# Running maxima of the edges: one row of 1024 edges per head, against chunks of 128 edges on 128 partitions

### What is the reference?

```python
left = jnp.einsum('eht,et->eh', el[src], mask)
right = jnp.einsum('eht,et->eh', er[dst], mask)
em_e = jnp.einsum('eht,et->eh', em, mask)
e = (left + right + em_e) / 3.0
e = jnp.where(e > 0, e, NEG_SLOPE * e)
e_max = jax.ops.segment_max(e, dst, num_segments=N)
e_exp = jnp.exp(e - e_max[dst])
e_sum = jax.ops.segment_sum(e_exp, dst, num_segments=N)
a = e_exp / e_sum[dst]
msg = feat_src[src] * a[:, :, None]
rst = jax.ops.segment_sum(msg, dst, num_segments=N)
```

### Which lines change?

The logits are laid out with the chunk as the innermost index, so that one turn of a 128 x 128 block puts each (visit, head, chunk) on its own partition, with its 128 edges along the free axis; one turn takes the maxima back. Each chunk is scanned forward and backward by itself. The first and last 32 columns are turned in 32 x 32 blocks, which puts the chunks of one head side by side; two scans over those give what the chunks before and after bring along, one more block turn puts these carries on the chunks' partitions, and two joins add them. The tables of penalties for this (448 values per chunk) are built in the node phase on VectorE, stored once and loaded per visit to 64 partitions; before, 1025 penalties went to 8 partitions. The core of the diff:

```diff
@@ node phase, VectorE
+            own = d_ext[:, 1:TN + 1].rearrange("p (r n) -> p r n", n=P)
             def short_dst():
-                dve.tensor_copy(d16[:, :], d_lin[:, :]).then_inc(derived, 1)
+                dve.tensor_copy(d16[:, :], d_ext[:, 1:TN + 1]).then_inc(derived, 1)
             def run_starts():
-                dve.tensor_tensor(starts[:, :], d_lin[:, :], dp_lin[:, :], ALU.not_equal).then_inc(step, 1)
+                dve.tensor_tensor(tabs[:, :, START], own, d_ext[:, 0:TN].rearrange("p (r n) -> p r n", n=P),
+                                  ALU.not_equal).then_inc(tabled, 1)
+            def apart_before():
+                dve.tensor_tensor(tabs[:, :, CUM], own, d_ext[:, 0:TN:P].unsqueeze(2).broadcast_to([TP, TR, P]),
+                                  ALU.not_equal).then_inc(tabled, 1)
+                dve.wait_ge(tabled, 2)
+                dve.memset(tabs[:, 0:TR:C, CUM], 1.0).then_inc(tabled, 1)
+            def apart_after():
+                dve.tensor_tensor(tabs[:, :, CUMB], own, d_ext[:, P + 1:TN + 2:P].unsqueeze(2).broadcast_to([TP, TR, P]),
+                                  ALU.not_equal).then_inc(tabled, 1)
+                dve.wait_ge(tabled, 4)
+                dve.memset(tabs[:, C - 1:TR:C, CUMB], 1.0).then_inc(tabled, 1)
+            def chunk_rows():
+                dve.wait_ge(tabled, 5)
+                for g in range(2):
+                    rows = slice(g * C, g * C + C)
+                    for to, of in ((NEXT, P - 1), (BACK, 2 * P)):
+                        dve.tensor_copy(tabs[:, rows, to:to + Q].rearrange("p c (a n) -> p c a n", n=C),
+                                        tabs[:, rows, of].unsqueeze(1).unsqueeze(1).broadcast_to([TP, C, Q // C, C])) \
+                            .then_inc(tabled, 1)
             def penalties():
-                dve.wait_ge(step, 8)
-                dve.tensor_scalar(pen[:, :], starts[:, :], NEG, None, ALU.mult).then_inc(derived, 1)
+                dve.wait_ge(tabled, 9)
+                dve.tensor_scalar(tabs[:, :, :], tabs[:, :, :], NEG, None, ALU.mult).then_inc(derived, 1)
-                  at={14: edge_tables, 16: short_dst, 18: run_starts, 20: penalties, 27: visit_rows, ...
+                  at={14: edge_tables, 16: short_dst, 18: run_starts, 20: apart_before, 22: apart_after, 24: chunk_rows,
+                      26: penalties, 27: visit_rows, ...
@@ edge phase, loads
-                sp.dma_start(penr[H * j:H * j + H, s, :], scr["pen"][row_of(g * GE, GE + 1)].rearrange("(a n) -> a n", a=1)
-                             .broadcast_to([H, GE + 1])).then_inc(in_[s], 16)
+                sp.dma_start(tabr[C * H * j:C * H * (j + 1), s, :],
+                             scr["tabs"][row_of(g), :, :].broadcast_to([H, C, TB])).then_inc(in_[s], 16)
@@ edge phase, VectorE
             def scans(k, s):
+                crossed = k * JOINED_BEFORE
                 dve.wait_ge(eT_ps, k + 1)
-                dve.tensor_tensor_scan(ps_e[0:2 * H, 0:GE], penr[:, s, 0:GE], ps_e[0:2 * H, 0:GE], NEG,
+                dve.tensor_tensor_scan(ps_e[:, 1, :], tabr[:, s, P:2 * P], ps_e[:, 0, :], NEG,
                                        ALU.add, ALU.max).then_inc(runf_ok, 1)
+                dve.wait_ge(runf_ok, k + 1)
+                dve.tensor_tensor_scan(ps_e[:, 2, ::-1], tabr[:, s, 2 * P:P:-1], ps_e[:, 1, ::-1], NEG,
+                                       ALU.add, ALU.max).then_inc(crossing, 1)
+                dve.wait_ge(crossing, crossed + BACK_SCANNED)
+                for i, at in enumerate((0, P - Q)):
+                    dve.transpose(edges_of[:, i * Q:i * Q + Q], ps_e[:, 2, at:at + Q]).then_inc(crossing, 1)
+                dve.wait_ge(crossing, crossed + ENDS_TURNED)
+                dve.tensor_tensor_scan(carry[:, 1:Q], tabr[:, s, 3 * P:3 * P + Q - 1], edges_of[:, Q:2 * Q - 1], NEG,
+                                       ALU.add, ALU.max).then_inc(crossing, 1)
+                dve.tensor_tensor_scan(carry[:, 2 * Q - 2:Q - 1:-1], tabr[:, s, TB - 1:TB - Q:-1], edges_of[:, Q - 1:0:-1],
+                                       NEG, ALU.add, ALU.max).then_inc(crossing, 1)
+                dve.wait_ge(crossing, crossed + CARRIES_SCANNED)
+                dve.transpose(carried[:, :], carry[:, :]).then_inc(crossing, 1)
+                dve.wait_ge(crossing, crossed + CARRIES_TURNED)
+                dve.scalar_tensor_tensor(ps_e[:, 3, :], tabr[:, s, 0:P], carried[:, Q - 1:Q], ps_e[:, 2, :],
+                                         ALU.add, ALU.max).then_inc(crossing, 1)
                 if not known(k, 1):
                     dve.wait_ge(m_ps, k)
-                dve.wait_ge(runf_ok, k + 1)
-                dve.tensor_tensor_scan(runm[:, ::-1], penr[:, s, GE:0:-1], ps_e[0:2 * H, GE - 1::-1], NEG,
-                                       ALU.add, ALU.max).then_inc(runm_ok, 1)
+                dve.wait_ge(crossing, crossed + JOINED_BEFORE)
+                dve.scalar_tensor_tensor(runm[:, :], tabr[:, s, 2 * P:3 * P], carried[:, Q:Q + 1], ps_e[:, 3, :],
+                                         ALU.add, ALU.max).then_inc(runm_ok, 1)
@@ edge phase, TensorE
             def turn_logits(k, s):
                 pe.wait_ge(e_ok, k + 1)
                 if not known(k, 1):
-                    pe.wait_ge(runm_ok, k)
-                for c in range(C):
-                    last = pe.transpose(ps_e[0:2 * H, c * P:(c + 1) * P], e[:, c * 2 * H:(c + 1) * 2 * H], ident[:, :])
-                last.then_inc(eT_ps, 1)
+                    pe.wait_ge(runf_ok, k)
+                pe.transpose(ps_e[:, 0, :], e[:, :], ident[:, :]).then_inc(eT_ps, 1)
             def turn_maxima(k, s):
...
-                for c in range(C):
-                    last = pe.transpose(ps_m[:, c * 2 * H:(c + 1) * 2 * H], runm[0:2 * H, c * P:(c + 1) * P],
-                                        ident[0:2 * H, 0:2 * H])
-                last.then_inc(m_ps, 1)
+                pe.transpose(ps_m[:, 0:JHC], runm[:, :], ident[:, :]).then_inc(m_ps, 1)
```

More of the change, by code:

```diff
@@ L43 @@
 K = V // 2
+JHC = 2 * H * C
+Q = 32
+TB = 3 * P + 2 * Q
+TP = G // 2
+TR = 2 * C
+TN = TR * P
 SLOTS = 4
@@ L65 @@
 ORDER = [(0, 0), (0, 1), (1, 0), (0, 2), (1, 1), (1, 2)] + [(x, i) for x in range(2, X) for i in range(3)]
-EL = EP // P
 class Kit:
@@ L169, in phase_nodes @@
         with ExitStack() as early:
[L170 to L173, removed]
+            d_ext = early.enter_context(nc.sbuf_tensor("d_ext", [TP, TN + 2], I32))
+            d16 = early.enter_context(nc.sbuf_tensor("d16", [TP, TN], U16))
+            tabs = early.enter_context(nc.sbuf_tensor("tabs", [TP, TR, TB], BF16))
             gcol, gcol_t, gcol_n = (early.enter_context(nc.sbuf_tensor(n, [P, 2], I32)) for n in ("gcol", "gcol_t", "gcol_n"))
@@ L277, in phase_nodes @@
         derived = sem("e_derived")
+        tabled = sem("e_tabled")
         passed_ok = sem("e_passed_ok")
@@ L281, in phase_nodes @@
         stored = sem("e_stored")
-        STORED = 5
+        STORED = 4
         UNIT, READY = 9, 11
@@ L312, in _ @@
                 load_x(c)
-            for dst, name in ((d_lin, "dst_lin"), (dp_lin, "dst_prev_lin")):
-                sp.dma_start(dst[:, :], io[name].rearrange("(p n) -> p n", p=P)).then_inc(dst_in, 16)
+            sp.dma_start(d_ext[:, :], io["dst_ext"]).then_inc(dst_in, 16)
             first = io["group_first"]
@@ L331, in _ @@
             sp.wait_ge(derived, 1)
-            sp.dma_start(scr["dst16"].rearrange("(p n) -> p n", p=P), d16[:, :]).then_inc(stored, 16)
+            sp.dma_start(scr["dst16"].rearrange("(p n) -> p n", p=TP), d16[:, :]).then_inc(stored, 16)
             sp.wait_ge(derived, 2)
-            sp.dma_start(scr["pen"][0:EP].rearrange("(p n) -> p n", p=P), pen[:, :]).then_inc(stored, 16)
-            sp.dma_start(scr["pen"][EP:EP + 1].rearrange("(p n) -> p n", p=1), pen[0:1, 0:1]).then_inc(stored, 16)
+            sp.dma_start(scr["tabs"].rearrange("(p g) c n -> p (g c) n", g=2), tabs[:, :, :]).then_inc(stored, 16)
             sp.wait_ge(visits_ok, 1)
@@ L514, in edge_tables @@
             def edge_tables():
-                dve.wait_ge(dst_in, 16 * 5)
+                dve.wait_ge(dst_in, 16 * 4)
                 dve.wait_ge(made, UNIT)
@@ L530, in edge_tables @@
                                       ALU.is_ge).then_inc(passed_ok, 1)
+            own = d_ext[:, 1:TN + 1].rearrange("p (r n) -> p r n", n=P)
+            NEXT, BACK, CUM, START, CUMB = 3 * P, 3 * P + Q, slice(0, P), slice(P, 2 * P), slice(2 * P, 3 * P)
             def short_dst():
-                dve.tensor_copy(d16[:, :], d_lin[:, :]).then_inc(derived, 1)
+                dve.tensor_copy(d16[:, :], d_ext[:, 1:TN + 1]).then_inc(derived, 1)
             def run_starts():
-                dve.tensor_tensor(starts[:, :], d_lin[:, :], dp_lin[:, :], ALU.not_equal).then_inc(step, 1)
+                dve.tensor_tensor(tabs[:, :, START], own, d_ext[:, 0:TN].rearrange("p (r n) -> p r n", n=P),
[18 more added lines that the diff above has]
```

(53 more changed lines are left out.)

### What did one profiled run look like?

How to read it: one execution, slowest core, us unless ns; L and a number is a source line. 1 busy time by engine, 2 the same in 40 slices (tenths; PEclk the granted TensorE clock), 3 DMA queues, 4 the chain that set the end, 5 groups by cost and what they waited for, 6 DMA issues and landing times. The chain is left out here.

```text
span 3135.7 us, 74963 instructions
## 1 busy us (share of the span) xinstructions
PE 2859.0 (91%) x21350; PEld 2369.6 (76%) x21351; DVE 2637.6 (84%) x4799; ACT 1698.2 (54%) x5754; POOL 1613.8 (51%) x1725
## 2 busy tenths in 40 slices
PE   8997599998999999899999999997599999999999
PEld 6565377777777777677777777776488888888899
DVE  5676699998999999899999999997687777777776
ACT  6552256665666666566666666665443333333343
POOL 3777677777777777777777777775000000000000
PEclk9998899999999999999999999998799999999999
DMA  8678876776777767667676777774210000000000
GB/s 316 216 254 301 308 203 201 201 210 197 208 213 201 210 199 210 196 203 210 200 210 200 212 213 204 205 204 131 83 59 22 21 22 21 22 21 18 18 23 11
DMA packets 275932, 500.29 MB, mean 160 GB/s; under 512 B 80679, under 2 KB 177474, under 8 KB 269008
## 3 DMA queue, kind: packets, MB, share of 16 engines
q0 software_dynamic: 85456, 282.69, 31.3%
q1 hardware_dynamic: 190336, 215.88, 21.7%
HBM read 410.81 MB, written 87.57 MB: 159 GB/s over the span
## 5 line engine op out<-in xcount | busy, mean ns | idle before, releaser
L945 POOL DMA_INDIRECT gat<-scratch_table,idx x1360 | 1307.3, 961 | 420.1 <-issue 411.4
L1297 PE MATMUL ps_s<-msg,oh 128*128 128x272 f32 x4000 | 1021.1, 404 | 106.0 <-ACT tmp L1010 56.3
L1297 PEld LDWEIGHTS ps_s<-msg,oh 128*128 128x128 f32 x4000 | 738.5, 192 | 251.7 <-ACT tmp L1010 108.6
L1019 ACT ACTIVATE acc<-acc,sc 128x33 f32<-128x33 f32 x2000 | 458.8, 340 | 224.2 <-DVE acc L1133 222.5
L1582 ACT ACTIVATE h<-ps_h,fsh,fsc 128x512 f32<-128x512 f32 (+1 forms) x416 | 290.8, 750 | 508.5 <-PE ps_h L1796 508.5
L1145 DVE TENSOR_TENSOR msg<-gat,ps_m 128x2048 f32<-128x2048 f32 x250 | 559.6, 2279 | 0.0
L1535 POOL DMA_DIRECT2D out<-y x13 | 9.8, 757 | 896.9 <-DVE y L1750 896.9
L1010 ACT ACTIVATE tmp<-ps_s,sc 128x33 f32<-128x33 f32 x2000 | 384.4, 304 | 17.2
L999 ACT CAST oh<-ps_o 128x1024 f32<-128x1024 bf16 x250 | 259.1, 1037 | 139.6 <-PE ps_o L1236 136.7
L1625 DVE CAST h_hi<-h 128x1024 fp32r<-128x1024 f32 (+1 forms) x208 | 137.3, 660 | 201.4 <-ACT h L1582 201.3
L1158 DVE TENSOR_TENSOR_SCAN runm<-penr,ps_e 16x1024 f32<-16x1024 bf16 x125 | 284.3, 2275 | 12.8
(11 more groups left out here) (222 smaller groups left out, 5158.8 us busy)
## 6 DMA issues: line engine op xcount, KB each, us to landing
d16r<-scratch_dst SPq DMA_DIRECT2D x250, 256.0 KB
scratch_acc<-acc SPq DMA_DIRECT2D x250, 136.0 KB
scratch_ahead<-stage SPq DMA_DIRECT2D x26, 1152.0 KB, 5.1
gat<-scratch_ahead POOLq DMA_DIRECT2D x26, 1152.0 KB
edge<-in_edge SPq DMA_DIRECT2D x250, 88.0 KB
gat<-scratch_table,idx POOLq DMA_INDIRECT x1360
scratch_table<-stage POOLq DMA_DIRECT2D x49, 144.0 KB, 5.3
xq<-in_xT SPq DMA_DIRECT2D x7, 896.0 KB, 9.9
```

Source lines behind the costliest of these rows:

```text
L945: pool.indirect_dma_start(out=gat[:, s, c, :], out_offset=None, in_=scr["table_rows"], in_offset=bass.IndirectOffsetOnAxis(ap=rows[:, at:a ...
L1019: act.mul(acc[:, new, cols], acc[:, old, cols], sc[:, j, 0, h:h + 1]).then_inc(scaled, 1)
L1297: last = pe.matmul(ps_s[j][:, 0:SUMS], oh[:, s, j, c, :], msg[:, 2 * (s % 2) + j, c, :], start=(c == 0), stop=(c == C - 1), skip_group_che ...
```

### What were the times without the change?

| | us |
|---|---|
| median of 3 runs | 3138.56 (3132.06 to 3139.44) |
| profiled execution, its span | 3135.7 |
| TensorE busy in the span | 2859.0 (91%) |
| VectorE busy | 2637.6 (84%) |
| ScalarE busy | 1698.2 (54%) |
| GpSimd busy | 1613.8 (51%) |
| between 1000 and 1500 us: TensorE, VectorE, GpSimd busy | 461.07, 470.69, 378.21 of 500 |
| last gather of the edge phase begins at | 2169.65 |
| first VectorE operation of the expert phase at | 2224.28 |

### What did the forecast say?

The prediction took GpSimd's gathers to set the edge phase's pace. From 3138.6 us it took 3 us for the last pair and added 2 us for the node phase: about 3137 us, no change, range 3127 to 3148 us.

### Did it help?

The kernel now needs 3.0% more time.

| kernel | median us | ratio to before, 95% interval |
|---|---|---|
| before | 3138.72 (3132.06 to 3139.44) | |
| changed | 3230.36 (3225.24 to 3235.68) | 1.0296 [1.0283, 1.0309] |

The change made the kernel 3% slower, by 92 us; 3127 to 3148 us had been forecast. The profiled executions took 3135.7 and 3232.4 us, so their difference is 96.7 us. Three instants cut each into phases: GpSimd's first load of rows gathered ahead (the edge phase begins), its last gather, and VectorE's first operation of the expert phase.

A forecast was written before the change was run, and what follows sets the result against it.

The forecast's parts named there:

- the edge phase is paced by GpSimd: Edge phase: GpSimd's gathers and own issuing fill 1190 of 1200 us, so freeing VectorE does not shorten the gathers.
- 235 us less in the edge phase: Edge phase: replacing two long scans in each of 125 pairs saves VectorE about 1.9 us a pair.
- 10 us more in the node phase: Node phase, first loop: building the penalty tables takes VectorE some 14 us against 3.8 us before.
- the nine small operations: Edge phase, each pair: two chunk scans, three block turns, two 31-element scans and two joins, estimated at 2.7 us with gaps.
- the +2 us charged for the node phase: Node phase, first loop: VectorE's 10 us of added work mostly fits its slack, so only 2 us lengthen the kernel.
- go to queues with room: Edge phase: the wider table loads, 64 rows where 8 stood, go to queues with room; no time charged.
- VectorE's slack: Node phase, first loop: VectorE is busy 22 to 26 us of each 40, so added work costs only 2 us.
- the strongest way to slower: Node phase: all 10 us delay the gathers, only 3 us return: 3146 us, or 3150 with delayed loads; chance of slower 0.12.
- The -3 us behind the last gather: After the last gather: the last pair gets shorter by about 2 us of scans and 1 us of turns.

### Why was the prediction wrong?

**What it had right: the edge phase is paced by GpSimd.** It was forecast that taking VectorE's time away there would shorten nothing. Over the whole kernel VectorE's busy time fell from 2637.6 to 2386.7 us, 251 us less (235 us less in the edge phase and 10 us more in the node phase had been estimated), TensorE's from 2859.0 to 2748.0 us, and the time from the first load of rows to the last gather went from 1806.8 to 1814.2 us. The freed time turned into waits: between 700 and 1900 us VectorE's idle time for the source terms' matmul rose from 20.4 to 94.5 us. That the nine small operations take about 2.7 us in place of 4.65 us came true too (2.74 us), in part by luck: they were estimated from one operation of 277 ns, and the two scans of 128 edges took 0.43 us each while the turns and the short scans took 0.20 to 0.25 us.

**What failed: the +2 us charged for the node phase, first of all by the transfers that it put at nothing.** The prediction counted VectorE's elements there. Of transfers it said that the wider table loads of the edge phase "go to queues with room", and no term of its sum stood for the one load and the two stores of the node phase that changed their shape. But the new tiles lie on 101 partitions, and a transfer of 101 rows does not spread: the 1414 KB store of the tables kept two packets under way at most and took 63.6 us, the load of the edges' destinations 36.5 us and the store of the same destinations as 16-bit integers 20.9 us, where the corresponding transfers of 128 rows had taken 5.2 us for the two loads and 6.0 us for the two stores. The load held up the loads of the nodes' features `x` queued behind it, and the second loop of the node phase could not start before the stores had landed, since its results take the memory in which the tables were built. The edge phase began 89.8 us late, and the kernel's end went with it.

**The main cause, shown.** The unfavourable number of rows is the cause of 83 of the 92 us: the changed kernel with the three transfers cut into 96 and 5 rows, and all else as it was, took 3147.1 us. With only the stores cut it took 3174.1 us, with only the load cut 3201.4 us, so the stores cost 56 us and the load 29 us. The kernel before with the same data laid out as 101 rows took 3216.6 us, 76 us more than it takes with 128 rows.

**The second part of the same step: VectorE's slack.** The added work of VectorE in the first loop was charged at 2 us, because VectorE was busy for only 22 to 26 us of each 40. That work was mis-sized only a little: 12.1 us against the estimated 14 us, since scaling the 7168 values took 2.0 us, less for each value than the scaling of 1616 values that it was estimated from. But it did not go into the slack. With the transfers cut into 96 and 5 rows, ScalarE waited 13.3 us in place of 5.2 us for VectorE's statistics in the first loop, the second loop began 8.5 us late (81.12 us in place of 72.66) and the edge phase 6.8 us late, while the tables' store had long landed. So VectorE's 8.3 us of added work passed nearly whole, although VectorE is far from full on average. The prediction had named this as the strongest way to slower, at 3146 us. As an account of the 92 us it falls far short; of what is left when the transfers are mended, 3147.1 us or 1.0022 [1.0011, 1.0032], it is the account that the trace bears out, though no run took VectorE's work out by itself. That the time falls on 3146 us is partly chance, since that sum also counted 3 us back behind the last gather and nothing for the edge phase.

**The -3 us behind the last gather**, forecast for the shorter scans and turns of the last pair, did not show in the changed kernel (54.6 us from the last gather to the experts before, 55.0 us after). Over all profiled executions the four with the new scans have 55.0, 50.3, 49.4 and 53.2 us there and the two with the old ones 54.6 and 53.9 us; one execution of each does not settle a difference of a few microseconds. The same holds of the 7.5 us by which the edge phase itself grew: the four with the new scans have 1811.9 to 1814.2 us, and the old scans on 101 rows had 1811.8 us, 5 us over the kernel before, with none of the new code.

### What carries over to other kernels?

A change is to be priced by every transfer that it reshapes, also those far from the loop that it is made for: look at the number of rows, not only at the bytes and at the mean share of the DMA engines. 101 rows made each transfer run row by row; cutting it into a multiple of 16 and a rest gave back 83 us for three added instructions. A mean share of busy time does not say that work added at one place is free: 8 us more on VectorE, 22 to 26 us busy of each 40, made the loop end 8.5 us later. And where an engine sets the pace by its own issuing, as GpSimd did with its gathers, 251 us less of another engine's work gained nothing.

### What did the runs show of the hardware?

- One row after another is slow by a factor and not by per cents: 1414 KB took 63.6 us in 101 rows and 7.4 us as 96 + 5 rows. By the Trainium skill ("DMA: Bandwidth & Descriptors", section "Why a DMA increments its semaphore by 16 and not by 1") the number of engines is the largest k up to 16 that divides the outermost size of both sides, which makes 1 for 101 rows, 16 for 96 and 5 for the rest. The trace agrees: 2 packets of this store at once at most in 101 rows, 16 in 96 + 5.
- A narrow transfer also holds up its issuer and wide ones behind it: SyncE needed 15.65 us for issuing one small load behind the load of 101 rows, where it takes 1.85 us before, and 35.84 us for the 1 KB store behind the tables, where it takes 0.25 us before. With the transfers cut into 96 and 5 rows the same two took 0.69 and 0.23 us.
- Short dependent operations gave part of their gain back. Right behind the joins VectorE now stands for 110.3 us in 83 pairs (1.33 us a pair) with nothing in the profile that it waited for; before, 17.5 us (0.21 us a pair) stood at this place:

```profile
L1170 DVE TENSOR_TENSOR acc<-acc,tmp 128x264 f32<-128x264 f32 x166 | 71.2, 429 | 110.3 <-issue 110.3
L1117 DVE TENSOR_TENSOR zm<-ps_z,edge 128x256 f32<-128x256 f32 x166 | 62.8, 420 | 94.7 <-PE ps_z L1320 94.5
```

  In the program the only instructions between the last join of maxima and this addition are register loads of the slots and waits for semaphores. That they were hidden behind the long scan before, and no longer are behind an operation of 348 ns, would fit; it was not tested. No cost of it can be told here: GpSimd sets the pace, and the edge phase grew by no more than 7.5 us.
